# Whole-width loads of the input and stores of the output: images 0 to 3 beside each other, then 4 to 7

**Profiler page.** One profiled execution on the slowest core, in us unless ns is written; L12 is line 12 of the kernel. 1 busy time (PEld: TensorE's weight loads), 2 busy tenths in 40 slices (PEclk: granted clock), 3 DMA queues, 4 the chain that ended last, 5 costly groups with the idle time before them and its releaser, 6 DMA issues.

```text
span 844.2 us, 61069 instructions
## 1 busy us (share of the span) xinstructions
PE 729.8 (86%) x27570; PEld 590.9 (70%) x27570; DVE 612.0 (73%) x1126; ACT 492.6 (58%) x1008; POOL 259.6 (31%) x284
## 2 busy tenths in 40 slices
PE   0589999999689999587779999999999999999970
PEld 0355555557258899432469999999989999999960
DVE  4466666665812322568758999999999999999975
ACT  0344444443332432366658888878878887888854
POOL 1122222210000000000224445454465656656533
PEclk9999999999879999789999999999999999999995
DMA  9200000000000000000000000000000000000006
GB/s 238 89 2 2 0 0 0 0 2 1 4 3 4 5 4 4 4 1 1 3 4 0 0 0 0 0 0 0 0 0 0 0 0 0 0 0 0 0 2 199
DMA packets 4062, 12.04 MB, mean 14 GB/s; under 512 B 1391, under 2 KB 1787, under 8 KB 3460
## 3 DMA queue, kind: packets, MB, share of 16 engines
q1 hardware_dynamic: 1716, 4.88, 2.1%
q10 hardware_dynamic: 1522, 4.21, 1.8%
q0 software_dynamic: 768, 2.10, 0.9%
HBM read 6.99 MB, written 4.19 MB: 13 GB/s over the span
## 4 chain that ended last, share of the span: by engine, by line
PE 66%; DVE 17%; ACT 8%; issue 5%; DMA 2%; POOL 2%; ACTq 0%; DVEq 0%; POOLq 0%
PE psum L1022 17%; PE psum L951 16%; PE psum L898 13%; PE psum L977 8%; PE psum L969 5%; DVE wide L608 5%; DVE wide L611 4%; ACT wide L423 4%; ACT wide L419 3%; PE psum L921 2%; DVE offs L696 2%; DMA xs<-in_x_dram 2%; DVE stats L643 1%; POOL out_dram L254 1%; DVE xs L652 1%
## 5 line engine op out<-in xcount | busy, mean ns | idle before, releaser
L509 ACT ACTIVATE wide<-psum 128x512 f32<-128x512 f32 x576 | 301.5, 600 | 15.1 <-PE psum L951 8.1
L951 PE MATMUL psum<-wide,sels 125*32 125x256 bf16 x4608 | 231.9, 275 | 3.1 <-issue 2.5
L1022 PE MATMUL psum<-wide 128*32 128x64 f32 x8192 | 194.9, 220 | 3.4 <-issue 3.4
L720 DVE TENSOR_SCALAR wide<-wide 128x1024 f32<-128x1024 f32 x256 | 180.2, 724 | 2.8 <-ACT wide L509 2.6
L1022 PEld LDWEIGHTS psum<-wide 128*32 128x32 f32 x8192 | 169.6, 110 | 5.2 <-issue 3.9
L727 DVE COPY wide<-psum 128x1024 f32<-128x1024 f32 x128 | 156.1, 1219 | 2.0
L359 POOL COPY wide<-offs 125x256 bf16 (+1 forms) x64 | 28.7, 449 | 389.3 <-DVE offs L696 212.7
L351 POOL TENSOR_SCALAR wide<-wide 128x512 f32<-128x512 f32 x64 | 135.9, 2123 | 7.2 <-ACT wide L509 7.2
L898 PE MATMUL psum<-img,offs 32*32 32x512 f32 x3456 | 112.3, 610 | 5.8 <-ACT img L451 5.8
L977 PE MATMUL psum<-wc,wide 32*64 32x128 f32 x4096 | 112.7, 283 | 1.3 <-issue 1.3
L816 PEld LDWEIGHTS psum<-wide 128*64 128x64 f32 x2048 | 70.3, 137 | 61.0 <-DVE wide L619 60.0
(11 more groups left out here) (101 smaller groups left out, 772.8 us busy)
## 6 DMA issues: line engine op xcount, KB each, us to landing
xs<-in_x_dram ACTq DMA_DIRECT2D x8, 256.0 KB, 10.7
xs<-in_x_dram SPq DMA_DIRECT2D x8, 256.0 KB, 10.1
out_dram<-wide SPq DMA_DIRECT2D x16, 128.0 KB, 3.5
out_dram<-wide POOLq DMA_DIRECT2D x16, 128.0 KB, 4.2
offs<-in_cw_dram ACTq DMA_DIRECT2D x1, 576.0 KB
sels<-in_sel_dram ACTq DMA_DIRECT2D x1, 562.5 KB
wide<-in_dsc_dram ACTq DMA_DIRECT2D x1, 288.0 KB
offs<-in_dwd_dram ACTq DMA_DIRECT2D x1, 288.0 KB
```

What stands on the lines that cost most here:

```text
L509: nc.scalar.activation(hat_tile(par, i), use_bank(par, hat_use(i)).rearrange("p (q n) -> p q n", q=2), ACT.Abs).then_inc(d_read, 1)
L720: nc.vector.tensor_scalar(v, v, 1.0, 1.0, ALU.min, ALU.subtract).then_inc(v_ready, 1)
L951: last = mm(bank[c, e * SL:(e + 1) * SL], sels[:, k, c], oc[0:NROW, par, :], start=(e == 0), stop=(e == 1))
L1022: last = mm(ps[O_BANK][C * q:C * q + C, cols], w, v, start=(group == 0), stop=(group == GROUPS - 1))
```

**Starting point.**

- median of 3 runs: 845.68 us (842.84 to 846.45)
- profiled execution: 846.11 us, of which the span of the trace is 844.2 us
- PE, busy: 729.8 us (86%)
- DVE, busy: 612.0 us (73%)
- ACT, busy: 492.6 us (58%)
- POOL, busy: 259.6 us (31%)
- moved by DMA: 12.04 MB in 4062 packets
- input loads: 16 transfers of 256 KB
- output stores: 32 transfers of 128 KB

**Task.**

```python
def _gn(v, G=16, eps=1e-05):          # every image by itself, in pairs of channels
    g = v.reshape(B_, G, C_ // G, H_, W_)
    m = jnp.mean(g, axis=(2, 3, 4), keepdims=True)
    s = jnp.var(g, axis=(2, 3, 4), keepdims=True)
    return ((g - m) / jnp.sqrt(s + eps)).reshape(v.shape)
...
x = x + _L0_conv_ref(_gn(x), ...)   # LSTM over the 64 rows, both directions, then a linear layer
x = x + _L1_conv_ref(_gn(x), ...)   # 3x3 convolution, two deformable line convolutions, fusion, batch norm, relu
return x
```

**Patch.** Place (q, b) now holds image 4b + q, so that images 0 to 3 are the first half of the columns and 4 to 7 the second. In DRAM the 128 channels of four consecutive images lie at one regular distance (16 KB), so one transfer can cover all 128 partitions.

A piece of the input is now loaded by two transfers of 128 partitions with 4 KB each (512 KB): SP loads the first 16 of its 32 rows and ACT the last 16. A chunk of the output is stored by a single transfer of 128 partitions with 4 KB each (512 KB): SP stores chunks 0, 2, 4 and 6 and POOL chunks 1, 3, 5 and 7. The counts that are waited for follow. The order of all other work is the same.

```diff
-        def load_x(queue, n, qs):
-
-            b, rows = n // 2, slice((n % 2) * S // 2, (n % 2 + 1) * S // 2)
-            for q in qs:
-                queue.dma_start(xv[C * q:C * q + C, b, rows], x[2 * q + b, :, rows, :]).then_inc(x_in[n], 16)
-
-        def store_out(queue, c, qs, landed):
+        def load_x(queue, n, part):
+
+            b, f0 = n // 2, n % 2 * (S // 2) + part * (S // 4)
+            rows = slice(f0, f0 + S // 4)
+            queue.dma_start(xv[:, b, rows], x[Q * b:Q * b + Q, :, rows, :].rearrange("q c f t -> (q c) f t")
+                            ).then_inc(x_in[n], 16)
+
+        def store_out(queue, c, landed):
 
             b, h0 = c // 4, 16 * (c % 4)
-            for q in qs:
-                queue.dma_start(out[2 * q + b, :, h0:h0 + 16, :],
-                                fin.rearrange("p (b h w) -> p b h w", b=2, h=S)[C * q:C * q + C, b, h0:h0 + 16]
-                                ).then_inc(landed, 16)
+            queue.dma_start(out[Q * b:Q * b + Q, :, h0:h0 + 16, :].rearrange("q c h w -> (q c) h w"),
+                            fin.rearrange("p (b h w) -> p b h w", b=2, h=S)[:, b, h0:h0 + 16]
+                            ).then_inc(landed, 16)
...
             for n in range(4):
-                load_x(sp, n, (0, 1))
+                load_x(sp, n, 0)
...
-            for c in range(8):
+            for c in range(0, 8, 2):
                 sp.wait_ge(fin_ready, c + 1)
-                store_out(sp, c, (0, 1), stored)
-            sp.wait_ge(stored, 16 * 8 * 2)
+                store_out(sp, c, stored)
+            sp.wait_ge(stored, 16 * 4)
...
-            for c in range(8):
+            for c in range(1, 8, 2):
                 pool.wait_ge(fin_ready, c + 1)
-                store_out(pool, c, (2, 3), stored_pool)
-            pool.wait_ge(stored_pool, 16 * 8 * 2)
+                store_out(pool, c, stored_pool)
+            pool.wait_ge(stored_pool, 16 * 4)
...
             for n in range(4):
-                load_x(act, n, (2, 3))
+                load_x(act, n, 1)
...
-                dve.wait_ge(x_in[n], 16 * Q)
+                dve.wait_ge(x_in[n], 16 * 2)
```

**Forecast.** The prediction took moving bytes by DMA to bound both ends: 846.11 less 4.65 us (loads) and 2.7 us (stores) gives 838.8 us for the profiled execution, 838.3 us as a median, in a range of 834.5 to 843.5.

**Outcome.** Faster: a run takes 1.1% less time than it did.

The changed kernel takes 836.05 us in the median of 4 runs (834.84 to 841.57) against 846.07 for the kernel before (4 runs, 842.84 to 846.45): a ratio of 0.989, with an interval of 0.986 to 0.992. Timed again on another occasion it took 838.04 us against 845.96, a ratio of 0.991 (0.989 to 0.993). The forecast was 838.3 us, 0.991, in a range of 834.5 to 843.5.

What follows compares the result with a forecast made beforehand.

Steps and rivals of the forecast that it cites:

- The place: First 34 us and last 30 us: moving the bytes bounds both ends, not issuing or DVE; the middle only shifts.
- The rate: Both ends: transfers of 128 partitions run at 356 GB/s (lower end 316), against 255 for loads and 289 for stores.
- B: Rival: packet size rather than partitions; only loads speed up, to 289 to 356 GB/s; 841.0 to 843.7 us; chance 0.13.
- The loads: Start: 4.19 MB of input takes 11.80 us instead of 16.45, a gain of 4.65 us (3.2 at 316 GB/s).
- The limit by DVE: Start: DVE's statistics alone would end at 16.1 instead of 22.11 us, so loads give at most 6.0 us.
- The cover of `avgs`: Start: `avgs`, behind the input on ACT's queue, still lands 1.06 us before DVE's copy; cost nothing.
- POOL's scaling of the weights: Before the LSTM: scaling ends at 24.03 us, PE needs the weights at 31.75; 7.7 us of cover.
- The stores: End: 4.19 MB of output takes 11.8 us instead of 14.5, a gain of 2.7 us (1.2 at 316 GB/s).
- POOL's issue of 128 partitions: Last output chunk: 0.49 to 1.96 us, hidden behind the queue's moving; cost nothing, 0.5 us if not.
- The sum: Whole kernel: 846.11 - 4.65 - 2.7 = 838.8 us for the profiled execution, 838.3 us on the median's scale.
- D: Rival: nothing gained at either end; 16 shared engines and DRAM set the rates, only issue time saved; 845.7 us; chance 0.12.
- E: Rival: slower; engines stepping over 128 DRAM rows 16 KB apart slow both ends to 197 GB/s; 857.3 us; chance 0.05.

Runs made afterwards that it cites:

- one run that changes more than the partitions (326): Changed kernel, but each output chunk stored by two 256 KB transfers of 64 partitions (SP, POOL): 326 GB/s, 8.15 us from DVE's last chunk to the end.

**Why the prediction was right.**

**The place.** Both ends were bound by moving and not by issuing or computing. The runs bear it out: DVE and ACT were as busy as before, and the ends moved with the rates.

**The rate** was the step that carried the sum, and it was taken too low. 356 GB/s came from three half microseconds of weights with rows of 2 KB; the run with 2 KB rows had 382, those with 4 KB 416 and those with 8 KB 420. The row stood at the right end, but it was that of short rows, at the tail of a load. The direction of the cause was right and is now shown for the loads: not packets (281 and 420 GB/s against B), but which partitions each transfer reaches (213 and 389), and to a smaller part which ones the other queue reaches meanwhile (219 and 257). For the stores it rests on one run that changes more than the partitions (326).

**The loads** were put at 4.65 us and gave 5.90 in one profile and 6.2 in the other. The limit by DVE, 6.0 us at any rate, was worked out wrongly: it fixed the first piece at 6.2 us, where 356 GB/s puts it, though a higher rate brings it sooner. It landed at 5.98 and 5.61 us, and with smaller pieces at 4.89, which gave 6.9 us.

**The cover of `avgs`** held: issued at 3.65 and landed 12.1 us later, at 15.75, it left 1.14 us before the copy (1.06 before). POOL's scaling of the weights ended at 18.10, 7.7 us before PE wanted them.

**The stores** were put at 2.7 us and gave 3.04. Two errors hide in that. By 386 GB/s the 14.5 us of moving would be 10.9, a gain of 3.6; but the start of the stores loses time that was put at 0.2 us at most. POOL's issue of 128 partitions took 0.53 to 0.74 us, at the lower end of 0.49 to 1.96, and it was "hidden" as the prediction had it for the last chunk. It was not hidden for POOL's first: the second chunk was ready at about 820.9, POOL issued it until 821.98, and DMA stood idle from 822.0 to 822.5. That step failed: the cover was looked for at the last chunk only. The gap is 0.5 us of the 1.46 that taking POOL away is worth. That the forecast of the stores came out close is partly luck, since a rate taken too low and a cover taken for granted work against each other.

**The sum** of 838.8 us for the profiled execution stood against 835.34: 1.25 us from the loads, 0.34 from the stores and 1.86 from the middle, which is chance. Against the second timing, 838.04, the 838.3 is off by 0.3, and that is luck: the ends gave 6.22 and 3.05 us in the profile of that timing, 1.9 more than the 7.35 of the forecast, and its profiled execution (835.86 us) lies 2.2 under its median.

**The rivals.** B is refuted as the main cause; 1.2 to 1.8 us are left to it. D fell with the rates. The rule of the Trainium skill that D named (DMA: Bandwidth & Descriptors, Issuing engines are not separate DMA queues) says that transfers from several engines run on the same 16 DMA engines and interleave, and that only issue time is saved by it. The traces agree as to the queues of the loads (399 GB/s from one, 416 from two). What moved the rate, at a DMA share of about 1, was which partitions a transfer reaches (213 and 389 GB/s), and D had left that out. E did not happen: 128 rows at a distance of 16 KB load at 416 and 420 GB/s.

**What to carry to other kernels.**

Look at the DMA share and the GB/s of a stretch together: a share of 1 at 250 GB/s says that packets are slow, and then it pays to ask which partitions each transfer reaches, and which ones those beside it reach, before asking how many or how large they are. Here a layout that lets one transfer cover all 128 partitions took 40% off the time in which the input moves (252 to 416 GB/s). Once the bytes came at full rate, their order and the first piece decided: pieces as whole transfers in order on one queue gave 0.7 to 1.0 us here, pieces with shorter rows 0.2.

**What was not expected of the hardware.**

The first two came as their runs expected, but the prediction had no price for them.

- Partitions 32 to 95 load at 389 GB/s and partitions 0 to 63 at 213, with the same number, size and queues.
- Sixteen narrow transfers, dealt out to two queues in another order, load at 219 in place of 257 GB/s.
- Stores from SP alone run at 406 GB/s and those from SP and POOL at 386, though two queues have the work, and the last one reports 0.5 us sooner.
- POOL takes 0.54 us to issue a store of 128 partitions and 0.49 for one of 32; only its first takes 0.74.
